# One PSUM bank for the bias gradient, a wait per half in the state update, three buffers for the second norm's rows

**Profile.** How to read it: one execution, slowest core, us unless ns; L and a number is a source line. 1 busy time by engine, 2 the same in 40 slices (tenths; PEclk the granted TensorE clock), 3 DMA queues, 4 the chain that set the end, 5 groups by cost and what they waited for, 6 DMA issues and landing times.

```text
span 1563.3 us, 22766 instructions; the slowest of 8 cores (1544.1 to 1563.3 us)
## 1 busy us (share of the span) xinstructions
PE 1406.2 (90%) x7825; PEld 698.3 (45%) x7825; DVE 737.5 (47%) x1278; ACT 493.9 (32%) x784; POOL 302.4 (19%) x209
## 2 busy tenths in 40 slices
PE   1687799999999899999998899999996998999998
PEld 0433444444554454544553444644443443444444
DVE  4445756656563655656555524532221221222488
ACT  2144554444454444445433321122111211211110
POOL 0028876654400001001101110000000000001041
PEclk9999999999999999999999999999998999999999
DMA  9974446658675522222174487489999999792584
GB/s 227 227 162 132 133 137 127 148 116 138 193 182 92 111 73 70 82 68 82 55 163 150 106 208 169 131 206 178 209 207 216 160 189 225 169 197 108 227 313 162
DMA packets 83524, 244.16 MB, mean 156 GB/s; under 512 B 7493, under 2 KB 7621, under 8 KB 79814
## 3 DMA queue, kind: packets, MB, share of 16 engines
q0 software_dynamic: 47440, 112.75, 36.3%
q1 hardware_dynamic: 26866, 89.67, 17.4%
q10 hardware_dynamic: 9092, 40.13, 11.2%
HBM read 262.46 MB, written 78.64 MB: 218 GB/s over the span
## 4 chain that ended last, share of the span: by engine, by line
PE 70%; DMA 12%; DVE 9%; issue 5%; ACT 1%; another core or an unknown queue 1%; POOL 1%; DVEq 0%; ACTq 0%; POOLq 0%; SPq 0%
PE prep L705 8%; PE u L969 7%; DMA w1u<-uw 6%; PE gate L935 5%; PE up L935 5%; PE u L867 5%; PE gate L938 5%; PE up L938 5%; PE up L770 4%; PE up L797 4%; PE prep L969 3%; PE gate L770 3%; DMA w1u<-suw 3%; PE gate L787 2%; DVE WT L1346 2%
## 5 line engine op out<-in xcount | busy, mean ns | idle before, releaser
L1470 DVE TENSOR_TENSOR act<-up,sgb 128x512 bf16<-128x512 f32 (+1 forms) x128 | 84.2, 658 | 320.6 <-PE up L938 200.7
L1126 ACT ACTIVATE sgb<-gate 128x512 bf16<-128x512 f32 (+1 forms) x128 | 73.1, 571 | 449.3 <-PE gate L938 233.0
L1346 DVE TENSOR_TENSOR WT<-WT,u 128x512 f32<-128x512 f32 x240 | 153.2, 679 | 42.8 <-PE u L867 42.2
L867 PE MATMUL u<-Gsb,Ktk 128*128 128x512 bf16 x480 | 127.2, 388 | 27.9 <-DVE WT L1346 26.8
L1096 ACT CAST Wbf<-WT 128x1024 bf16<-128x1024 f32 x120 | 124.7, 1041 | 5.7 <-DVE WT L1346 5.6
L1664 POOL DMA_INDIRECT hx<-h2m,sl x28 | 29.1, 1039 | 429.9 <-DVE sl L1453 424.2
L705 PE MATMUL prep<-hft,s_thK 128*128 128x512 bf16 x448 | 105.0, 379 | 5.2 <-ACT hft L1034 2.8
L1606 POOL TENSOR_SCALAR x2b<-x2b,silc 128x1024 f32<-128x1024 f32 x28 | 80.9, 2889 | 34.1 <-DMA x2b<-wmod 32.9
L938 PE MATMUL gate<-hfe,pair 128*128 128x512 bf16 x256 | 65.2, 401 | 21.8 <-DMA w1u<-uw 21.8
L867 PEld LDWEIGHTS u<-Gsb,Ktk 128*128 128x128 bf16 x480 | 43.6, 99 | 84.0 <-issue 48.0
L787 PE MATMUL gate<-Wbf,Kft 128*128 128x512 bf16 x256 | 79.6, 385 | 0.0
(11 more groups left out here) (261 smaller groups left out, 2297.0 us busy)
## 6 DMA issues: line engine op xcount, KB each, us to landing
hx<-zero ACTq DMA_DIRECT2D x4, 5120.0 KB, 32.0
x2b<-wmod POOLq DMA_DIRECT2D x32, 512.0 KB, 5.7
yx<-ring SPq DMA_DIRECT2D x32, 512.0 KB, 7.0
xb<-x SPq DMA_DIRECT2D x18, 512.0 KB, 5.5
wmb<-wmod SPq DMA_DIRECT2D x16, 512.0 KB, 17.1
hx<-zero ACTq DMA_DIRECT2D x4, 2048.0 KB, 17.5
pair<-gw POOLq DMA_DIRECT2D x4, 2048.0 KB, 29.4
w1u<-uw POOLq DMA_DIRECT2D x4, 2048.0 KB, 45.3
```

Of the source, the lines that this page charges most:

```text
L867: m = t.matmul(U[jh][:, 0:512], Ktk[s % 2][:, cc * D + dt * P:cc * D + (dt + 1) * P], Gsb[:, cc * D + jh * 512:cc * D + (jh + 1) * 512], s ...
L1346: v.tensor_add(w, w, U[jh][:, 0:512]).then_inc(S["v_W"], 1)
L1470: v.tensor_mul(act[k % 2][:, fj * ACW:fj * ACW + COLS[k]], R[2 + n % 2][:, 0:COLS[k]], sgb[n % 2][:, 0:COLS[k]]).then_inc(v_act, 1)
```

**Starting point.**

| | before |
|---|---|
| time, median of 3 (lowest to highest) | 1566.66 us (1562.12 to 1639.56) |
| profiled execution, span of its slowest core (core 1) | 1563.3 us |
| spans of the 8 cores in it | 1544.1 to 1563.3 us |
| TensorE busy | 1406.2 us (90%) |
| VectorE busy | 737.5 us (47%) |
| ScalarE busy | 493.9 us (32%) |
| `WT` adds on VectorE (L1346) | 240, 679 ns each |
| `u` matmuls on TensorE (L867) | 480, 388 ns each; 27.9 us idle before them |

**Computes.**

```python
h = layernorm(x) * (1 + ca) + sa                 # x: 4 x 4096 x 1024
def step(carry, kvq):                            # one token; W 1024 x 1024, b 1024
    W, b = carry
    g = 2.0 / 1024 * (W @ k + b - v)
    W = W - 0.01 * outer(g, k)
    b = b - 0.01 * g
    return (W, b), W @ q + b
x = x + ga * scan(step, (W0, b0), (K, V, Q))     # K, V, Q = h @ theta_K.T, ...
h = layernorm(x) * (1 + cb) + sb
x = x + gb * (shared_ffn(h) + top2_of_8_experts(h))
```

**Change tried.** Three edits. The bias is held as two rows of 512 instead of one of 1024, so that the bias step sums both halves into rows 0 and 1 of a single bank, with one VectorE add and one cast; the matmuls that add the bias pick a row (and, where the values' constant is added too, two rows) by a stationary tile of ones and zeros. In the update steps and in the first gradient product each half waits for the add of its own bank instead of both adds. `h2m` has three buffers instead of two. The rest is renaming and set-up.

```diff
-            h2m = TA("h2m", [P, 2 * D], BF16)
+            h2m = TA("h2m", [P, 3 * D], BF16)
-            b_f32 = TA("b_f32", [1, D], F32)
-            bb = TA("bb", [P, D], BF16)
+            b_f32 = TA("b_f32", [2, 512], F32)
+            bb = TA("bb", [P, 512], BF16)
+            sel_half = TA("sel_half", [P, 2], BF16)
+            col_half = TA("col_half", [P, 3], BF16)
...
         elif kind == "b":
-            uses = [[("v_b", AT["v_b", step] - 1)], [("v_b", AT["v_b", step])]]
+            uses = [[("v_b", AT["v_b", step])]]
...
+            def half_rows(jh):
+                return ap(sel_half, jh, [[2, P], [0, P]])
...
-                                t.matmul(R[jh][:, 0:512], ones_q[:, :], bb[:, jh * 512:(jh + 1) * 512],
-                                         start=False, stop=False)
+                                t.matmul(R[jh][:, 0:512], half_rows(jh), bb[:, :], start=False, stop=False)
...
                     elif kind == "g":
...
-                            if s:
-                                after(t, "v_W", "wa", s - 1, DT - 1)
                         for jh in range(2):
+                            if cc == 0 and s:
+                                t.wait_ge(S["v_W"], AT["v_W", ("wa", s - 1, DT - 1)] - 1 + jh)
...
                     elif kind == "b":
                         s = arg[0]
+                        b = A[BANK[step, 0]]
+                        free_bank(t, step)
                         for jh in range(2):
-                            b = A[BANK[step, jh]]
                             after(t, f"e_G{jh}", "g", s, 1)
-                            free_bank(t, step, jh)
                             for cc in range(2):
-                                m = t.matmul(b[0:1, 0:512], ones_q[:, 0:1],
+                                m = t.matmul(b[0:2, 0:512], col_half[:, 1 - jh:3 - jh],
                                              Gsb[:, cc * D + jh * 512:cc * D + (jh + 1) * 512],
-                                             start=(cc == 0), stop=(cc == 1))
-                            m.then_inc(S["p_b"], 1)
+                                             start=(jh == cc == 0), stop=(jh == cc == 1))
+                        m.then_inc(S["p_b"], 1)
                     elif kind == "u":
...
-                        else:
-                            after(t, "v_W", "wa", s, dt - 1)
                         for jh in range(2):
+                            if dt:
+                                t.wait_ge(S["v_W"], AT["v_W", ("wa", s, dt - 1)] - 1 + jh)
...
-                        s_.copy(bb[0:1, :], b_f32[0:1, :]).then_inc(S["a_b"], 1)
+                        s_.copy(bb[0:2, :], b_f32[:, :]).then_inc(S["a_b"], 1)
...
                     elif kind == "b":
-                        for jh in range(2):
-                            v.wait_ge(S["p_b"], AT["p_b", step] - 1 + jh)
-                            q = b_f32[0:1, jh * 512:(jh + 1) * 512]
-                            v.tensor_add(q, q, A[BANK[step, jh]][0:1, 0:512]).then_inc(S["v_b"], 1)
+                        after(v, "p_b", *step)
+                        v.tensor_add(b_f32[:, :], b_f32[:, :], A[BANK[step, 0]][0:2, 0:512]).then_inc(S["v_b"], 1)
...
                     elif kind == "l2c":
...
-                        if c16 >= 2:
-                            v.wait_ge(st_hx[c16 % 2], 32 * (c16 // 2))
-                            after(v, "p_ht", "ht", g - 2)
+                        if c16 >= 3:
+                            v.wait_ge(st_hx[c16 % 3], 32 * (c16 // 3))
+                            after(v, "p_ht", "ht", g - 3)
```

More of the change, by code:

```diff
@@ L221, in signals @@
         "kt": ["p_kt", "a_kt"], "sc": ["p_rhs", "p_rhs", "e_rhs0", "e_rhs1"], "g": ["p_g", "p_g", "e_G0", "e_G1"],
-        "o": ["p_o", "p_o", "v_o", "v_o", "v_x2"], "b": ["p_b", "p_b", "v_b", "v_b", "a_b"],
+        "o": ["p_o", "p_o", "v_o", "v_o", "v_x2"], "b": ["p_b", "v_b", "a_b"],
         "u": ["p_u", "p_u"], "wa": ["v_W", "v_W"], "wc": ["a_W"], "l2a": ["v_var2", "a_rstd2"], "l2b": [], "l2c": ["v_h2"],
@@ L340, in build_program @@
         ld_h2T = [sem(f"ld_h2T{i}") for i in range(3)]
-        st_hx = [sem("st_hx0"), sem("st_hx1")]
+        st_hx = [sem(f"st_hx{i}") for i in range(3)]
         ld_g = [sem("ld_g0"), sem("ld_g1")]
@@ L353, in build_program @@
         a_own, a_c, a_init, a_W0, a_xT, a_g2 = (sem("a_" + n) for n in ("own", "c", "init", "W0", "xT", "gate"))
-        v_own, v_mod, v_flag, v_act, v_y, v_x3, v_z, v_out, v_clamp = (sem("v_" + n) for n in (
-            "own", "mod", "flag", "act", "y", "x3", "z", "out", "clamp"))
-        g_set, g_own, g_row, g_clamp = sem("g_set"), sem("g_own"), sem("g_row"), sem("g_clamp")
+        v_own, v_mod, v_flag, v_act, v_y, v_x3, v_z, v_out = (sem("v_" + n) for n in (
+            "own", "mod", "flag", "act", "y", "x3", "z", "out"))
+        g_set, g_own, g_row, bounded = sem("g_set"), sem("g_own"), sem("g_row"), sem("bounded")
         (o_w, o_hx, o_g, o_sg, o_u, o_act, o_y, o_ye, o_st) = (sem("o_" + n) for n in (
@@ L627, in tensor_prog @@
                         {"k": lambda: t.wait_ge(S["v_thK"], 1), "v": lambda: t.wait_ge(S["v_thV"], 1),
-                         "kw": lambda: t.wait_ge(ld_vb, 16), "q": lambda: t.wait_ge(S["v_thQ"], DT),
+                         "kw": lambda: t.wait_ge(ld_vb, 32), "q": lambda: t.wait_ge(S["v_thQ"], DT),
                          "es": lambda: t.wait_ge(a_init, 2)}[kind]()
@@ L799, in tensor_prog @@
                         for jh in range(2 * i):
-                            t.matmul(R[2 + jh][:, 0:512], ones_q[:, :], bb[:, jh * 512:(jh + 1) * 512],
-                                     start=False, stop=False)
+                            t.matmul(R[2 + jh][:, 0:512], half_rows(jh), bb[:, :], start=False, stop=False)
                     elif kind == "g":
@@ L827, in tensor_prog @@
                             after(t, "a_q", "q", j, DT - 1)
-                        row0 = ap(s_ident, 0, [[P, P], [0, P]])
                         for jh in range(2):
@@ L833, in tensor_prog @@
                                          start=(et == 0), stop=False)
-                            t.matmul(b[:, 0:512], row0, bb[:, jh * 512:(jh + 1) * 512], start=False, stop=False)
+                            t.matmul(b[:, 0:512], ap(s_ident, jh, [[P, P], [0, P]]), bb[:, :], start=False, stop=False)
                     elif kind == "o":
@@ L876, in tensor_prog @@
                         for i in range(DT):
-                            q = (g % 2) * D + i * P
+                            q = (g - NPRE) % 3 * D + i * P
                             m = t.transpose(b[:, i * P:(i + 1) * P], h2m[:, q:q + P], s_ident[:, :])
@@ L1144, in load_rows @@
                     if e == 0:
-                        s_.wait_ge(st_hx[0], 16 * NCH)
-                        s_.wait_ge(st_hx[1], 16 * NCH)
+                        for i in range(3):
+                            s_.wait_ge(st_hx[i], 32 * len(range(i, NCH, 3)))
                         s_.wait_ge(v_flag, 1)
@@ L1250, in vector_prog @@
                     elif kind == "vrow":
+                        v.wait_ge(ld_const, 16 * 5)
+                        v.tensor_add(sel_half[:, :], s_ident[:, 0:2], s_ident[:, 2:4])
                         v.wait_ge(S["p_vr"], 2)
@@ L1277, in vector_prog @@
                             v.scalar_tensor_tensor(dst[:, :], dst[:, :], 0.5, tmpo[:, :],
-                                                   op0=ALU.max, op1=ALU.mult).then_inc(v_clamp, 1)
+                                                   op0=ALU.max, op1=ALU.mult).then_inc(bounded, 1)
                     elif kind == "gr":
@@ L1352, in vector_prog @@
                             if NPRE:
-                                v.wait_ge(g_clamp, 2)
+                                v.wait_ge(bounded, 2)
                             else:
-                                v.wait_ge(v_clamp, 2)
+                                v.wait_ge(bounded, 2)
                         elif cc:
@@ L1386, in vector_prog @@
                         c16 = g - NPRE
-                        if c16 >= 2:
-                            v.wait_ge(st_hx[c16 % 2], 32 * (c16 // 2))
-                            after(v, "p_ht", "ht", g - 2)
+                        if c16 >= 3:
+                            v.wait_ge(st_hx[c16 % 3], 32 * (c16 // 3))
+                            after(v, "p_ht", "ht", g - 3)
                         after(v, "a_rstd2", "l2a", g)
                         own_.wait()
-                        v.scalar_tensor_tensor(h2m[:, (c16 % 2) * D:(c16 % 2 + 1) * D], tmpo[:, :], lnt2[:, 15:16],
+                        v.scalar_tensor_tensor(h2m[:, (c16 % 3) * D:(c16 % 3 + 1) * D], tmpo[:, :], lnt2[:, 15:16],
                                                sb_bc[:, :], op0=ALU.mult, op1=ALU.add).then_inc(S["v_h2"], 1)
@@ L1617, in gpsimd_prog @@
                         if i:
-                            g.wait_ge(g_clamp, 1)
+                            g.wait_ge(bounded, 1)
```

(24 more changed lines are left out.)

**Effect.** The kernel now needs 1.8% less time.

The changed kernel took 1536.94 us (median of 4, 1536.46 to 1538.76) against 1564.93 us: ratio 0.9823, interval 0.9806 to 0.984, so 28 us less. In a second comparison the ratio was 0.9805, 0.9768 to 0.9842.

A forecast was written before the change was run, and what follows sets the result against it. TensorE's own work was taken to set the time, so only its idle time could be won. Terms of 11, 7 and 6 us made 24, less about 4 back: 1566.7 less 20 gives 1547 us, between 1531 and 1562.

The forecast's parts named there:

- the first term: Filler step after the bias step waits for a bank a bias add holds: 16.1 us of waits, 11 us counted as won.
- The 10 us of VectorE work: In the bias steps, VectorE drops 15 adds of 667 ns, 10 us of work, named beside the 11 us of bank wait.
- The wait for each half: Update steps: waiting per half starts TensorE one add earlier, at most 15 us over 23 waits; 7 us counted.
- The third buffer: Scatter of the second norm's rows: VectorE stands 10.1 us ahead of adds TensorE needs; a third buffer wins 6 us.
- What comes back: About 4 us returning as new waits, on the casts of the stripes or the chain of the triangular inverse.
- The way to slower: Whole program: denser TensorE work lowers the granted clock three to four hundredths, about 1600 us; slower by over 2% at 0.04.
- The experts' part: Experts' part should simply begin earlier, its weight loads being released by the same program's progress; no size of its own.

**Why the prediction was right.**

The prediction was 1547 us, 20 less than before, with a range of 1531 to 1562, and within 2% the likeliest; the kernel took 1536.9, 28 less. The mechanisms were the right ones. On the odd cores, from one of which the sum was made, the first term was too small; on the even ones, which the sum left out, the gain was smaller, and they now end last.

**Main cause: the bias step's bank.** Two PSUM banks serve all filler products in turn. The old bias step took both until VectorE had added the halves to the bias; VectorE does that behind all it has queued, and the filler product behind the bias step stood for it, 18.1 us in all on an odd core. Done in one bank, the next product finds the other free: on the odd cores the waits are 0.5 us. With this part alone the odd cores' update part, the stretch from the first to the last update step, took 717.7 us instead of 736.2, and the kernel's ratio was 0.9851 (0.9792 to 0.991), where the whole change had 0.9823. Taking both banks again until the bias add was done, with no work added, gave all of it back, 736.9 us and ratio 1.0012; a second VectorE add of the same length gave back 0.7 us (by the mean spans of the odd cores over all executions 4.9 us of 21.3, not clear of the scatter). So it is the turn of the banks, not the shorter work.

**The term that was mis-sized.** Of 16 us of wait for the bias add the prediction counted 11, and 18.5 were won on the odd cores. It held that only TensorE's idle time could be won, so a wait could cost no more than its own length. But TensorE's clock fell in some of them: in a stand of 4.73 us for a bias add the granted clock went from 1.00 to 0.50, the lower level of 1.2 GHz, stayed there until about 534 us of the execution, over 4 us after work began again, and eight matmuls took 3.57 us instead of 1.89. Of the 18 us that core 1's update part got shorter with the bias step alone, 10.9 were idle time and 7.1 were the same matmuls done faster. The page "TensorE: Matmul & The Clock Gate" of the Trainium skill, section "HAM oscillation — how this bites in real kernels", tells of waits for loads after which the next work starts at the low clock; the 0.50 of this trace agrees, here after a wait for VectorE. The 10 us of VectorE work that the prediction named beside this term were worth 0.7 us in the update part, less than the 3 us by which two executions of one kernel differ.

**The wait for each half** was counted as 7 us. Alone it took 6.0 us off the odd cores' update part and 9.4 off their mean span over all executions; beside the bias step it was 11.1 and 8.7, within the scatter the same. On the even cores it gave 2.5 us or nothing. Alone it halved the odd cores' waits for the state adds (29.3 to 14.8 us), but all of TensorE's waits together fell by 8.3 only (69.2 to 60.9, from 108 to 915 us): other waits rose by the rest.

**The third buffer** was counted as 6 us from the row of an odd core, where VectorE stood 10.1 us for the scatter. On the odd cores it gave 0 to 4, within the scatter. Even cores stand longer, 17 us on average, and their update part got 12 to 14 shorter. Without it an even core ended last in all four executions kept.

**What comes back** was put at 4 us, as new waits on the casts of the stripes or on the chain of the inverse. With the bias step alone the waits for the state adds rose from 29.3 to 34.0 us: about that size, but in another place. With the whole change the waits for the inverse's tiles rose on core 1 from 5.0 to 6.9 us, and those for the casts of the stripes did not appear.

**The kernel ends with another kind of core now.** The sum was made from core 1 alone, then the slowest. The odd cores' update part fell by 33.1 us and not by the 20 of the sum; the even cores' fell by 20.5. Before, the slowest odd core ended 13 us behind the slowest even one (1563.3 and 1550.1); after, an even core ended last in six of the seven executions kept. That is why the time fell by 28 and not by more, and it is luck for the forecast, which had not looked at the even cores. There the single bank helps less: they wait for the bias add for 10.6 us still, of 18.7, since, as core 6's timeline shows it, a short step between takes the free bank and the product behind it needs the bias step's bank again. The bias step alone made their update part 7.5 us shorter, and the third buffer is their largest part.

**The way to slower** was a denser TensorE whose clock would fall, 1600 us. The opposite happened: with fewer waits the granted clock of core 1's update part rose from 0.98 to 1.00. The experts' part, from the first shared-expert matmul to the end, began earlier, as forecast, and took as long as before on the odd cores (682.5 us, then 681.0); on the even ones it took 852 us in both executions with three buffers and 856 to 860 in all kernels with two, and why isn't shown.

**What to carry to other kernels.**

When one step in a fixed order takes every buffer of a small pool, the step behind it waits for the slowest queue that has to free them, however small the work; look for a tiny operation (here a 1x512 add) as the releaser of the busiest engine, and give it one buffer. One free buffer serves one step only: where a second step comes before the slow queue has caught up, the wait is back, as on the even cores (10.6 of 18.7 us left). The page "Perfetto Trace Analysis" of the Trainium skill, section "Matmuls", asks that independent products rotate through PSUM banks; here the rotation was there, and one step used it up, at 18.5 us on the odd cores. Where cores run different programs, make the sum for each kind, since the one that ends last may change, and price a long wait of TensorE by the matmuls behind it too.

**What the runs showed of the hardware.**

- An add from PSUM took VectorE 0.67 us on one partition and the same on two (1x512: 667 ns; 2x512: 668 ns), so the halves as two rows cost one add instead of two. ScalarE's cast of the bias fell from 1044 ns (1x1024) to 617 ns (2x512).
- The granted clock answered to a single wait: on core 1 before, 0.86 and then 0.50 within the stand of 4.73 us, and 0.93 in the stretch from 534 us, over 4 us after the matmuls began at 529.68. At the low clock a product of eight matmuls took 3.57 us, at the high one 1.89. On core 6 after the change a stand of 4.80 us for the bias add was followed by a granted clock of 0.50 (404 to 406 us) and the same 3.57 us.
